# A step's weighted sum issued in two halves of 256 queries, and the maxima's products one behind each head

### Which function is being tuned?

```python
scores = jnp.einsum('bqhd,bkhd->bhqk', q, k) * scale
w = jax.nn.softmax(scores, axis=-1)
out = jnp.einsum('bhqk,bkhd->bqhd', w, v)
```

### What does the change do?

The function for the weighted sum takes a half: 256 of the 512 queries. The first half of the step before is issued behind the second head's score and piece, the second half at the end of the step. The waits stand in the first half, the signal in the second. Of a step's pieces one is issued behind each head; where a step has more than four, the surplus stands behind the first head.

```diff
-            def weigh(G):
+            def weigh(G, half):
...
-                pe.wait_ge(s_p.sem, s_p.at(HG * (G + 1)))
-                if s == 0:
-                    pe.wait_ge(s_acc.sem, s_acc.at(U))
+                queries = slice(half * CH // 2, (half + 1) * CH // 2)
+                if half == 0:
+                    pe.wait_ge(s_p.sem, s_p.at(HG * (G + 1)))
+                    if s == 0:
+                        pe.wait_ge(s_acc.sem, s_acc.at(U))
                 for j in range(HG):
-                    last = pe.matmul(acc[32 * j:32 * j + 2 * DH, :], vst[0:r, s, g * HG + j, :],
-                                     probs[0:r, G % 2, j, :], start=(s == 0), stop=(s == KT - 1))
-                last.then_inc(s_av.sem, 1)
+                    last = pe.matmul(acc[32 * j:32 * j + 2 * DH, queries], vst[0:r, s, g * HG + j, :],
+                                     probs[0:r, G % 2, j, queries], start=(s == 0 and half == 0),
+                                     stop=(s == KT - 1 and half == 1))
+                if half == 1:
+                    last.then_inc(s_av.sem, 1)
...
-                for j, pieces in ((odd, 2), (1 - odd, 0), (2 + odd, end), (3 - odd, 0)):
+                first = max(end - n - 3, 1)
+                for j, pieces in ((odd, first), (1 - odd, 1), (2 + odd, 1), (3 - odd, 1)):
                     score(U, s, j, h).then_inc(s_st.sem, 1)
                     order.append(j)
                     h += 1
                     for _ in range(min(pieces, end - n)):
                         take_piece(n)
                         n += 1
+                    if G and j == 1 - odd:
+                        weigh(G - 1, 0)
                 if G:
-                    weigh(G - 1)
-            weigh(NU * KT - 1)
+                    weigh(G - 1, 1)
+            for half in range(2):
+                weigh(NU * KT - 1, half)
```

### Where does the old version spend its time?

How to read it: one execution, slowest core, us unless ns; L and a number is a source line. 1 busy time by engine, 2 the same in 40 slices (tenths; PEclk the granted TensorE clock), 3 DMA queues, 4 the chain that set the end, 5 groups by cost and what they waited for, 6 DMA issues and landing times. The chain is left out here.

```text
span 4702.6 us, 64190 instructions
## 1 busy us (share of the span) xinstructions
PE 4271.7 (91%) x24152; PEld 2081.8 (44%) x24152; DVE 3455.5 (73%) x6168; ACT 2813.6 (60%) x5356; POOL 244.8 (5%) x190
## 2 busy tenths in 40 slices
PE   5799999879999896999988999869999986999998
PEld 2333333434444473444444478723333343444447
DVE  4799999569999556999942224569999954999954
ACT  2377777627777642777752224317777761777764
POOL 2000000100000121000010000110000012000012
PEclk8799999979999997999998989979999996999999
DMA  5500000150000005000000010160000006000001
GB/s 162 94 12 12 8 12 9 37 110 12 16 12 12 22 25 105 16 12 12 12 11 30 0 36 1 37 113 12 8 12 12 9 28 120 12 12 12 15 5 38
DMA packets 80695, 145.03 MB, mean 31 GB/s; under 512 B 16721, under 2 KB 34706, under 8 KB 77983
## 3 DMA queue, kind: packets, MB, share of 16 engines
q1 hardware_dynamic: 72084, 121.49, 10.1%
q10 hardware_dynamic: 8302, 19.44, 2.7%
HBM read 96.61 MB, written 44.27 MB: 30 GB/s over the span
## 5 line engine op out<-in xcount | busy, mean ns | idle before, releaser
L882 DVE TENSOR_REDUCE at_mpart<-at_mxp 128x1 f32<-128x512 f32 x4352 | 2706.6, 682 | 232.1 <-PE at_mxp L764 218.9
L855 ACT ACTIVATE at_probs<-at_scores 128x512 f32<-128x512 f32 (+1 forms) x4377 | 2278.1, 607 | 613.3 <-PE at_scores L781 611.8
L781 PE MATMUL at_scores<-qst,kst 64*128 64x512 f32 (+1 forms) x4377 | 1594.9, 449 | 46.4 <-ACT at_probs L855 10.2
L764 PE MATMUL at_mxp<-kst,qst 62*128 62x512 f32 x4352 | 1372.2, 438 | 93.3 <-PEq L470 85.6
L781 PEld LDWEIGHTS at_scores<-qst,kst 64*128 64x128 f32 (+1 forms) x4377 | 717.7, 184 | 1379.1 <-ACT at_probs L855 1277.6
L792 PE MATMUL at_acc<-at_probs,at_vst 128*32 128x512 f32 (+1 forms) x9088 | 1214.4, 606 | 22.1 <-ACT at_probs L855 17.6
L764 PEld LDWEIGHTS at_mxp<-kst,qst 62*128 62x128 f32 x4352 | 723.2, 190 | 252.1 <-issue 96.7
L792 PEld LDWEIGHTS at_acc<-at_probs,at_vst 128*32 128x32 f32 (+1 forms) x9088 | 179.1, 108 | 327.0 <-ACT at_probs L855 220.1
L519 PE MATMUL pj_ps<-attn,w 128*128 128x512 f32 x256 | 126.4, 640 | 50.7 <-DVE attn L550 47.2
L1023 DVE RECIPROCAL op_rd<-op_po 128x16 f32<-128x16 f32 x80 | 18.7, 233 | 206.8 <-PE op_po L976 206.6
L1691 DVE TENSOR_TENSOR ex_hid_low<-ctxT,ex_hid_high 128x512 fp32r<-128x512 f32 x56 | 38.7, 691 | 139.6 <-ACT ex_hid_high L1626 139.6
(11 more groups left out here) (221 smaller groups left out, 3876.8 us busy)
## 6 DMA issues: line engine op xcount, KB each, us to landing
qst<-q_parts SPq DMA_DIRECT2D x450, 64.0 KB, 2.3
q_parts<-pj_parts SPq DMA_DIRECT2D x40, 512.0 KB, 6.2
k_parts<-pj_parts SPq DMA_DIRECT2D x34, 512.0 KB, 4.8
kst<-k_parts ACTq DMA_DIRECT2D x36, 200.1 KB, 12.1
kst<-k_parts SPq DMA_DIRECT2D x36, 200.1 KB, 11.4
kst<-k_parts ACTq DMA_DIRECT2D x24, 256.0 KB, 15.3
kst<-k_parts SPq DMA_DIRECT2D x24, 256.0 KB, 14.7
qst<-m_scratch SPq DMA_DIRECT2D x160, 8.0 KB
```

The source lines that it names most:

```text
L764: last = pe.matmul(mxp[:, n % 4, 0:width], qst[rows, u % QRING, i, qt * P:(qt + 1) * P], kst[rows, g, i, key:key + width], start=True, sto ...
L781: return pe.matmul(score_bank(h)[0:r, :], kst[rows, U % NG, j // 2, s * P:s * P + r], qst[rows, U % QRING, j // 2, :], start=True, stop=True)
L855: nc.scalar.activation(probs[0:r, G % 2, order[h], :], score_bank(h)[0:r, :], ACT.Exp, scale=1.0 / DH ** 0.5).then_inc(s_p.sem, 1)
L882: nc.vector.reduce_max(mpart[:, u % 2, e, i * QT + qt, part:part + 1], mxp[:, n % 4, 0:whole[part][1]], AX).then_inc(s_mt.sem, 1)
```

### What were the times without the change?

| | before |
|---|---|
| time, median of 3 runs | 4701.75 us (4701.28 to 4704.15) |
| the profiled execution: its time / its span | 4704.45 / 4702.6 us |
| TensorE matmul busy | 4271.7 us (91%), 24152 instructions |
| TensorE weight load busy | 2081.8 us (44%) |
| VectorE busy | 3455.5 us (73%) |
| ScalarE busy | 2813.6 us (60%) |
| mean granted TensorE clock | 0.946 |
| reduction of the pieces (L882, VectorE) | 2706.6 us busy, 232.1 idle before |
| exponentials (L855, ScalarE) | 2278.1 us busy, 613.3 idle before |
| weighted sum (L792, TensorE) | 1214.4 us busy, 9088 instructions |

### What did the forecast say?

It took a loop through TensorE and ScalarE as the bound before, VectorE and TensorE after, at 2.60 us a step; 1,050 x 0.07 is 70 us less, last units a few: 4,630 us, 8 in 10 between 4,560 and 4,750.

### Faster or slower?

The kernel now needs 2.3% less time.

| | before | after |
|---|---|---|
| time, median of 4 runs | 4702.25 us (4701.28 to 4704.15) | 4595.19 us (4589.0 to 4603.59) |
| ratio, 95% interval | | 0.9773 (0.9755 to 0.9791) |
| the profiled execution: its time / its span | 4704.45 / 4702.6 us | 4603.59 / 4601.8 us |
| TensorE busy, instructions | 4271.7 us, 24152 | 4205.3 us, 33240 |
| ScalarE busy | 2813.6 us | 2924.6 us |

The account below looks back on a forecast made before the run.

Parts of the forecast that it names:

- this loop: In a step of 2.67 us: first score, ScalarE's exponential, fourth score on three banks, weighted sum of 0.99 us; claimed as bound.
- ScalarE's answer: First score at 601.78, ScalarE answers at 602.38; claimed to drop out of what bounds a step after the change.
- VectorE gets its blocks evenly: In the steps with pieces: claimed that the change feeds VectorE its four blocks evenly; no size of its own.
- about 2.53 us a step for VectorE: VectorE's bound on a step after the change: 4.06 blocks at 0.62 us and the turn.
- TensorE's need for a step: TensorE's bound after the change: twice a pair, the next pair and half a sum, 2.3 to 2.66 us.
- Half a sum: TensorE's time for one half of the weighted sum: about 0.56 us, half of 0.85 and all of 0.14, an estimate.
- the gain of a step with pieces: 0.07 us in each of about 1,050 steps, 70 us less in all.
- The coupling: VectorE and TensorE, close and coupled by four banks, were to make a step 2.60 us.
- the last units add a few: The last units were to add a few us to the 70 us gained.
- The way to slower: Rival: TensorE becomes the limit, half a sum nearer 0.7 us, step 2.75 us, about 4,790 us; slower given 0.3.

### Why was the prediction right, and which terms were off?

The main cause of the 107 us is half a weighted sum standing where TensorE used to wait for ScalarE. Before, a full step was a loop: the first score, 0.60 us to its exponential, 0.52 us of that, 0.13 us to the fourth score (it needs the bank of the first, of three), 0.43 us to the sum, 0.99 us of sum: 2.67 us. Now it takes 2.48 us. The prediction named this loop as the bound and said that the change takes ScalarE's answer out of it. Both held. With the sum in halves and the pieces (the score blocks for the maxima) left where they were, the kernel took 4594.67 us, as with the whole change (4595.19); with the pieces alone moved it took 4698.64 us, 1.0005 of the kernel before (0.9992 to 1.0018).

"VectorE gets its blocks evenly" was no part of the gain. VectorE's share rose from 93.73 to 98.85% in a stretch of 100 us, but as a consequence: with the halves alone and the pieces not moved it rose to 98.89. With reductions of half the width the old kernel's full step stayed at 2.67 us, and the changed kernel's units at 40.6 and 33.78 us. VectorE did cost the old kernel something in one step of a unit, the one with five score blocks for the maxima instead of four (2.97 us, with the short reductions 2.71), and the old kernel gained 0.4% by them. The prediction's estimate of about 2.53 us a step for VectorE is close to the 2.54 that a unit of 16 steps comes to, yet the limit was TensorE beside it.

TensorE's need for a step was put at 2.3 to 2.66 us; it is 2.48. Half a sum takes 0.57 us (forecast 0.56), a first pair 0.34 us, and the way from the second pair to the sum 0.33 us, not up to 0.43. In the old step the weight load of the fourth score (0.18 us) started only when ScalarE had freed the bank; that this is the difference was not isolated. The Trainium skill says in "TensorEngine Tiling (Array Packing)", section "Key Properties", that a change of the tiling mode drains the engine; the trace agrees in kind: two halves take 1.14 us from start to next score where the whole took 0.99, with one more change between 64-row and 128-row products.

The term that was mis-sized is the gain of a step with pieces, put at 0.07 us (2.67 to 2.60, the 2.60 being taken because TensorE and VectorE are close and coupled by four banks). Averaged over a unit a step fell from 2.69 to 2.54 us with 2,048 keys and from 2.69 to 2.60 with 1,601, together 122 us instead of about 70. The coupling didn't come true: in a full step TensorE's order runs through without a wait.

The step that failed outright is "the last units add a few", a gain in the units in which no piece is left. They cost 20.7 us. There seven banks serve the scores, and the old step had no wait for a bank to fill: ScalarE was busy 20.00 of 20 us, with four exponentials in 1.96 us. The change puts the third and fourth score behind a half sum, and that half waits for the fourth exponential of the step before: 1.03 us from the fourth score to the start of its exponential, 0.64 to the half, 0.57 of that, 2.24 us in all. One more change of the array's shape would by the same rows have made the step about 2.00 us, an estimate. With the last unit's sums left whole and at the end the last units were back at 31.19 and 25.05 us and the kernel took 4566.33 us.

The way to slower (TensorE the limit at 2.75 us) had the right engine and the wrong size: half a sum cost 0.57 and not 0.7 us, and pairs didn't fall apart. A slower kernel came out another way: with the pieces moved and the whole sum in the middle it took 4794.23 us, since the sum holds the third and fourth score back and the next sum then waits for their exponentials. More than half of that loss (49 of the 84 us in the attentions) is in the last units.

### What carries over to other kernels?

A wait of TensorE for another engine is filled with work of its own that depends on an earlier step, in pieces short enough that the next score isn't held back: half of the sum in the middle gave 2.3%, all of it there cost 2.1%. An engine that is busy 94% of the time need not be the limit; shortening its instructions tells. A stretch of the same loop with another limit is looked at by itself: where ScalarE was already full, the same split made a step 0.28 us longer, as it held back scores behind a sum that waits for the exponentials of the step before.

### What was not expected of the hardware?

With VectorE's reductions at 0.62 us each, back to back for 99% of a stretch, and TensorE's chain at 2.48 us a step, two engines were level within 1% in a full step; a busy share could not tell which of them bound, and taking VectorE down to 61% moved the median unit by nothing that shows at 0.01 us.
